# SiLU of the state-space stage: one burst of two 2048-column activations, or four blocks of 1024 columns

## The diff under test

The one burst at step 10 becomes four blocks of 1024 columns, each at a step of its own. The skip branch of chunk q gets its SiLU in chunk q itself, at steps 2 and 5. The convolved inputs of chunk q+1 get theirs in chunk q, the first half at step 8 and the second at step 11. The semaphore counts follow: four increments for a chunk where there were two.

```diff
+    SILU_SK, SILU_XS = (2, 5), (8, 11)
...
-                eng.wait_ge(s_silu, 2 * p)
+                eng.wait_ge(s_silu, 2 * HALF * p)
...
-            def silu(p):
-                if p == 1:
+            def silu_skip(p, j):
+                if p == 0:
                     act.wait_ge(s_cv, CV0 + SUB)
-                    act.activation(sk[0][:], sk[0][:], ACT.Silu).then_inc(s_silu, 1)
-                wait_drained(act, "CV3", p)
+                else:
+                    wait_drained(act, "SK3", p)
+                both = sk[p % 2][:, HALF * j:HALF * (j + 1)]
+                act.activation(both, both, ACT.Silu).then_inc(s_silu, 1)
+
+            def silu(p, j):
+                wait_drained(act, f"CV{HALF * j + 1}", p)
                 if p >= 2:
                     act.wait_ge(s_ux, 2 * (p - 1))
-                act.activation(xs[p % 2][:], cv, ACT.Silu).then_inc(s_silu, 1)
-                act.activation(sk[p % 2][:], sk[p % 2][:], ACT.Silu).then_inc(s_silu, 1)
+                cols = slice(HALF * j, HALF * (j + 1))
+                act.activation(xs[p % 2][:, cols], cv[:, cols], ACT.Silu).then_inc(s_silu, 1)
...
+                if n in SILU_SK:
+                    silu_skip(q, SILU_SK.index(n))
                 if p < NCH:
-                    if n == 10:
-                        silu(p)
+                    if n in SILU_XS:
+                        silu(p, SILU_XS.index(n))
...
-                dve.wait_ge(s_silu, 2 * p + 1)
+                dve.wait_ge(s_silu, 2 * HALF * p + HALF)
```

## What the kernel has to compute

```python
skip = jnp.einsum('bld,ed->ble', xn, skip_w)
x = jnp.einsum('bld,ed->ble', xn, in_w)
xc = conv_b + sum((xp[:, k:k + L, :] * conv_w[:, k] for k in range(Dc)))
x = jax.nn.silu(xc)
...
def step(h, inp):
    xt, dt, bt, ct = inp
    h = jnp.exp(dt[:, :, None] * A) * h + (dt * xt)[:, :, None] * bt[:, None, :]
    y = jnp.einsum('ben,bn->be', h, ct)
    return (h, y)
...
y = jnp.swapaxes(ys, 0, 1) + W_D * x
y = y * jax.nn.silu(skip)
out = jnp.einsum('ble,de->bld', y, out_w)
```

## The kernel as it stood

| | |
|---|---|
| time, median of 3 | 2331.74 us (2327.31 to 2332.01) |
| profiled execution, its own time | 2336.43 us |
| its span | 2334.7 us |
| mixer's steps, roughly | 700 to 1640 us of the span |
| VectorE busy between 960 and 1080 us | 112.82 of 120 us |
| TensorE busy there | 99.21 us |
| GpSimd busy there | 103.93 us |
| ScalarE busy there | 81.89 us |
| granted TensorE clock there | 0.90 |

### Profiler output for the unedited kernel

One profiled execution on the slowest core, in us unless ns is written; L12 is line 12 of the kernel. 1 busy time (PEld: TensorE's weight loads), 2 busy tenths in 40 slices (PEclk: granted clock), 3 DMA queues, 4 the chain that ended last, 5 costly groups with the idle time before them and its releaser, 6 DMA issues. The chain is left out here.

```text
span 2334.7 us, 36824 instructions
## 1 busy us (share of the span) xinstructions
PE 2037.2 (87%) x11867; PEld 1650.0 (71%) x11868; DVE 1832.8 (79%) x2448; ACT 1363.3 (58%) x2431; POOL 1117.4 (48%) x750
## 2 busy tenths in 40 slices
PE   7999999999777888888787878766799999999985
PEld 5888788887534555555564546554699999999985
DVE  6666666666588999999999999998488888888621
ACT  7435554456346676666767676743477776666421
POOL 0101110100067989797989898984034344344331
PEclk9999999999887898989797989676799999999998
DMA  9010101102122231323232313132466666766586
GB/s 289 28 46 27 45 18 45 45 27 71 63 76 93 79 121 64 122 79 114 87 114 86 114 68 121 68 124 91 185 206 231 220 201 211 239 203 210 188 295 216
DMA packets 106874, 287.68 MB, mean 123 GB/s; under 512 B 20902, under 2 KB 82998, under 8 KB 87638
## 3 DMA queue, kind: packets, MB, share of 16 engines
q1 hardware_dynamic: 93478, 268.61, 32.2%
q0 software_dynamic: 13296, 17.83, 3.8%
HBM read 241.76 MB, written 48.84 MB: 124 GB/s over the span
## 5 line engine op out<-in xcount | busy, mean ns | idle before, releaser
L1433 POOL TENSOR_TENSOR m_work<-m_ux,m_bb 128x1024 f32<-128x1024 f32 x256 | 604.0, 2373 | 74.3 <-DVE m_hh L1842 65.0
L1645 ACT ACTIVATE m_da<-m_dl,m_A 128x512 f32<-128x512 f32 (+1 forms) x512 | 332.0, 681 | 185.7 <-DVE m_hh L1842 184.6
L1852 DVE TENSOR_TENSOR m_work<-m_hh,m_cb 128x1024 f32<-128x1024 f32 x256 | 312.6, 1221 | 43.5 <-PE m_cb L1971 22.6
L1997 PEld LDWEIGHTS m_y<-m_ident,m_work 128*128 128x128 f32 x2048 | 292.7, 163 | 56.4 <-issue 39.3
L1997 PE MATMUL m_y<-m_ident,m_work 128*128 128x128 f32 x2048 | 326.3, 312 | 1.2 <-DVE m_work L1852 1.2
L1842 DVE TENSOR_TENSOR_SCAN m_hh<-m_da,m_carry,m_work 128x1024 f32<-128x1024 f32 x128 | 299.9, 2343 | 6.1 <-ACT m_work L1656 5.9
L1842 DVE TENSOR_TENSOR_SCAN m_hh<-m_da,m_work 128x1024 f32<-128x1024 f32 x128 | 292.1, 2282 | 8.7 <-ACT m_carry L1666 8.7
L2395 PE MATMUL e_h<-e_xTh,e_w1h 128*128 128x256 f32 x992 | 282.3, 285 | 10.0 <-DVE e_ac L2324 5.1
L2395 PE MATMUL e_h<-e_xTl,e_w1h 128*128 128x256 f32 x992 | 278.9, 281 | 0.0
L2395 PE MATMUL e_h<-e_xTh,e_w1l 128*128 128x256 f32 x992 | 278.8, 281 | 0.0
L363 POOL TENSOR_TENSOR small<-mv,eps_ln 128x4 f32<-128x4 f32 x16 | 3.2, 199 | 525.5 <-DVE mv L543 525.5
(11 more groups left out here) (377 smaller groups left out, 5044.8 us busy)
## 6 DMA issues: line engine op xcount, KB each, us to landing
m_bb<-scratch_bT SPq DMA_DIRECT2D x64, 1024.0 KB, 4.7
m_first<-in_w SPq DMA_DIRECT2D x20, 2048.0 KB, 8.4
e_w<-in_w SPq DMA_DIRECT2D x20, 2048.0 KB, 8.3
m_first<-in_w SPq DMA_DIRECT2D x20, 1024.0 KB, 10.9
e_w<-in_w SPq DMA_DIRECT2D x20, 1024.0 KB, 10.9
scratch_rec<-empty SPq DMA_DIRECT2D x35, 260.0 KB, 7.0
e_xg<-scratch_rec SPq DMA_DIRECT2D x31, 260.0 KB, 2.7
e_b<-in_b SPq DMA_DIRECT2D x40, 128.0 KB, 3.0
```

Source lines behind the costliest of these rows:

```text
L1433: pool.tensor_tensor(bx[:, u % NB], ux[:, cols], slot.to_broadcast([P, HALF, T]), ALU.mult).then_inc(s_bx, 1)
L1645: act.activation(da[u % NA][:, i, i:T], dl[q % 2][:, e, i:T], ACT.Exp, scale=A[:, at:at + 1]).then_inc(s_exp, 1)
L1852: dve.tensor_tensor(hc[:, u % 4], hh[:, u % 2], cb[:].rearrange("p (o t) -> p o t", o=1).to_broadcast([P, HALF, T]), ALU.mult).then_inc(s_ ...
L1997: last = mm(y[:, s, i * P:(i + 1) * P], hc[:, u % 4, i, s * P:(s + 1) * P], ident[:], is_transpose=True, start=False, stop=(n % NST == NST ...
```

## On the chip

The kernel now needs 2.2% more time.

The kernel after the change takes 2384.51 us (2382.02 to 2388.57, 4 runs) against 2331.88 us before (2327.31 to 2336.47, 4 runs): ratio 1.0223, 95% interval 1.0208 to 1.0237. It is 52.6 us slower. The profiled execution took 2382.02 us, and its span is 2380.3 us.

What follows compares the result with a forecast made beforehand. VectorE was taken to bound the mixer, TensorE in steps 2 to 9. Block costs of 5.4 us a chunk, less 1.4 and 0.3, left 3.7; seven chunks made 26 us, giving 2356 us, range 2337 to 2372.

Steps and rivals of the forecast that it cites:

- What sets the pace, and how much the old burst was worth: Mixer: VectorE sets the pace, TensorE in steps 2 to 9; removing the burst's 1.40 us stall at step 13 wins about 10 us.
- The block of step 2: Steps 2 to 5: 3.6 us of ScalarE delays exponentials, an eviction and the convolution; 2.6 us a chunk lost to TensorE.
- The block of step 5: Mixer step 5: a later eviction of CV2, then of the piece behind it; about 1.0 us a chunk.
- The block of step 8: Mixer step 8: exponentials that miss their scan; about 0.8 us a chunk.
- The block of step 11: Mixer step 11: exponentials that miss their scan; about 1.0 us a chunk.
- The last chunk's two skip blocks: Last chunk, with no pieces to evict: the two blocks cost next to nothing.
- The strongest way to the other side: Evictions and two buffers have more slack, four blocks hide wholly, only the burst's stall goes: 2321 us; faster by over 0.2%: 0.09.

## Afterwards

### Why the prediction was right in direction and wrong in size

The main cause of the 52.6 us: each of the four blocks is 3.6 us of ScalarE, of which two table loads of 1.28 us are the larger part, and all four stand directly behind an eviction that ScalarE had to wait for, 0.6 to 4.4 us, with exponentials and, for three of them, another eviction due right after. Where no such eviction stands ahead, at the block of step 11 in the first chunk and at both blocks of the last chunk, the steps grew by 0.1 us at most. TensorE then waits for that eviction, and in two places its granted clock falls as well, about 17 us of the whole. Both halves, the length and the place, are shown by runs; each is set against the kernel before as measured beside it (2338.3 or 2339.4 us). With the blocks in place but copies instead of SiLU, so without the loads, the kernel took 2328.1 us, 10 below the kernel before. With the loads in place but the skip blocks in steps without such an eviction (12 and 14) and the convolved inputs whole at step 10, it took 2327.7, 11.7 below; the same work with the skip blocks at 2 and 5 took 2364.5, 26 above. What each single block cost is read from the intervals between scans, as no run moves one block alone.

- **What sets the pace, and how much the old burst was worth.** The prediction said that VectorE sets it, TensorE in steps 2 to 9, and that no more than about 10 us can be won by taking the burst's stall away. This held closely: the interval of the stall shrank by 12.8 us in every kernel in which nothing else came in its place, 3.0 of it in the first chunk, whose burst has one more SiLU, and the two fastest kernels ended 10 and 11.7 us below the kernel before. Between steps 2 and 9 of the chunk read, TensorE was busy for 32.47 of 32.50 us.
- **The block of step 2, predicted at 2.6 us a chunk.** It cost 29.8 us in seven chunks, 4.3 a chunk. This term was mis-sized. The mechanism was read rightly: late exponentials, a late eviction, a late convolution. With matmuls of zero weights that kept the clock up, the same two intervals cost 19.6 us, 2.8 a chunk, close to the forecast. The missed term is the clock: in six of the seven chunks the convolution that had waited 2.46 to 2.65 us ran at a mean granted clock of 0.68 and took 5.40 us instead of 3.60. The prediction put this at nothing.
- **The block of step 5, predicted at 1.0.** It cost 7.1 us in seven chunks, 1.0 a chunk.
- **The block of step 8, predicted at 0.8.** This is the step that failed most. The prediction counted the exponentials that miss their scan (8.1 us in seven chunks, 1.2 a chunk) and put the turned pieces behind them at nothing, without a reason. But the second turned piece waited 3.50 us, the mean clock behind it was 0.67, and the product of step 12 waited 2.53 us for its C row. That is 13.6 us on top, all of it in the six chunks that have this piece, or 1.9 averaged over seven; the figure is an estimate, from 0.8 us of growth and 12.8 us that the burst's stall gave back. Half of that (6.7 us) went when the clock was kept up; the other half stayed, the waiting itself.
- **The block of step 11, predicted at 1.0.** It cost 6.3 us, all in the six chunks that evict an output piece ahead of it, or 0.9 averaged over seven.
- **The last chunk's two skip blocks, predicted at next to nothing.** That chunk grew by 0.1 us.

In sum the steps grew by 7.6 us a chunk, averaged over seven, where 3.7 were predicted; the clock is 2.4 of the difference (17 us over seven chunks), and the waits behind the block of step 8 are most of the rest. The predicted 3.7 us a chunk would have given 2357.6 us rather than the 2356 that were named, which changes nothing in this. The Trainium skill, in "TensorE: Matmul & The Clock Gate" under "Part 1: The HAM clock gate", states that a gate passes half of the clock's pulses, 1.2 GHz, when the array has been idle, and all, 2.4 GHz, when it has been busy; by this rule the pieces behind a new wait can run at half rate. The trace agrees, with 5.40 against 3.60 us at a mean clock of 0.68. The section also says of the rise to the full clock that its moment varies from run to run. Here the fall varied: waits of 2.46 to 2.65 us were followed by 5.40 us in six chunks and by 3.70 in one.

The strongest way to the other side was that evictions and buffers have more slack than was read, and all four blocks hide. In the steps chosen they did not: ScalarE comes to a block only after its wait for the piece ahead, 2.62 us at step 2 and 0.81 at step 5 in the chunk read, and not at the step's start. Two of the blocks did hide at steps 12 and 14; a kernel with all four in such steps was not run.

On the table loads: the Trainium skill, in "ScalarE: Activation LUTs" under "What ACT_TABLE_LOAD costs", gives about 1283 ns for the load and about 2.66 us for every switch with its drain. The load agrees with the trace, 1.28 us. The longer figure does not: the activation before the load to SiLU ended at 938.22 us and SiLU began at 939.53, and the exponentials began at 941.91, 1.32 us after SiLU's end at 940.59. The rule in the section "Table sets: the hidden batching unit" of that page of the Trainium skill, to batch activations by table set, names what the change undid: seven pairs of loads became thirty. The trace agrees that each excursion costs two loads of 1.28 us, but the number of loads alone did not set the time: 23 pairs took 26 us more or 11.7 us less than the kernel before, by the steps of the skip blocks.

### What to carry to other kernels

Each cut of a burst that needs another table adds two loads: here 2.56 us of loads for 1.06 us of work. In this kernel cutting paid only where each part began while its engine still had slack, so look at what the engine waits for just ahead of the slot and at what it owes just behind it: steps 12 and 14, without an eviction ahead, took the skip blocks for under 1 us, and steps 2 and 5 took them for 33 us. When an engine off the critical path releases a shared bank, price its delay on the engine that waits for the bank, and add what that engine's clock can lose in the wait: here 1.8 us behind a wait of 2.5.

### What the hardware showed that was not expected

A wait of TensorE can cost more than itself. After 2.46 us of waiting, with a full clock shown up to the wait's end, the mean granted clock of the next 5.4 us was 0.68 and the piece took 1.8 us longer. This is not strict: in one of seven chunks after the change, and in three of seven with only the skip blocks early, waits of 2.47 to 2.65 us were followed by a piece of 3.70 us at full clock. The two matmul sequences that filled the waits, 1.8 and 2.7 us of zero weights, kept the clock at 1.00 and left waits of 0.75 to 1.11 us, and made the kernel 18 us shorter between its first and last scan while adding work.
